# Norms with tokens on partitions, a spectrum mixed from PSUM and a reordered pass in a four-layer image network

### What is the reference?

```python
def _ln_t(v, eps=1e-5):                      # layer norm of a token, over its 96 channels
    m = jnp.mean(v, axis=-1, keepdims=True)
    s = jnp.var(v, axis=-1, keepdims=True)
    return (v - m) / jnp.sqrt(s + eps)

# _L1_conv_ref: norm of each token, similarities in a window, top 8, feed-forward
        x_n = x_flat / jnp.maximum(n, NORM_EPS)
        sims = jnp.einsum('bpc,bpwc->bpw', x_n, win_n)
        top_sim, top_idx = jax.lax.top_k(sims, K)
        wts = jax.nn.softmax(top_sim, axis=-1)
        agg = jnp.einsum('bpk,bpkc->bpc', wts, feats)
        x_ln = (x_flat - mu) / jnp.sqrt(var + LN_EPS) * ln_w + ln_b
        enhanced = agg + x_ln
        h = jax.nn.relu(jnp.einsum('bpc,dc->bpd', enhanced, w1) + b1)
        ffn = jnp.einsum('bpd,cd->bpc', h, w2) + b2
        out = enhanced + ffn

# _L2_attn_ref: Fourier transform over the tokens
        h = jax.nn.relu(_bn(jnp.einsum('bnc,hc->bnh', x, w1), ...))
        X = jnp.fft.fft(h, axis=1, norm='ortho')
        xr = jax.nn.relu(X.real * rd - X.imag * idg + rb)
        xi = jax.nn.relu(X.imag * rd + X.real * idg + ib)
        y = jnp.fft.ifft(xr + 1j * xi, axis=1, norm='ortho').real

# _L3_attn_ref: linear attention, six heads
        attn = jnp.einsum('bhnd,bhmd->bhnm', q, k) * D ** (-0.5)
        y = jnp.einsum('bhnm,bhmd->bhnd', attn, v)

# the whole
    x = _L0_conv_ref(x, ...)                 # expand 96 to 576, 5x5 depthwise, gate, project
    x = x + _L1_conv_ref(_gn(x), ...)
    t = _to_tokens(x)
    t = t + _L2_attn_ref(_ln_t(t), ...)
    t = t + _L2_ffn_ref(_ln_t(t), ...)       # fp8 operands, 96 to 384 to 96
    t = t + _L3_attn_ref(_ln_t(t), ...)
    t = t + _L3_ffn_ref(_ln_t(t), ...)
```

### Which lines change?

The layer norms and the norm of layer 1 are computed with tokens on partitions: TensorE transposes blocks of 98 (or 112) tokens into PSUM, VectorE takes `bn_stats` and `bn_aggr` of each block, ScalarE makes the reciprocal root for all blocks at once, VectorE and ScalarE scale four blocks each, TensorE transposes them back and ScalarE or VectorE copies the result. The keys and values of the linear attention are no longer formed for each token: the Gram matrix of the normalised tokens (with a column of ones) is multiplied by the key weights and by the value weights. The spectrum's real part is scaled by ScalarE, and VectorE adds the imaginary part straight from PSUM. GpSimd's norms go. The orders of gate, expansions, router, weight mixing and convolution steps change. Three constant matrices and their loads go, and the sign of the inverse transform's cosine matrix is turned.

```diff
...
+                    def turn_tokens(p, src, tag):
+
+                        for t in range(8):
+                            m = pe.transpose(p[0:KT, t // 4, (t % 4) * C:(t % 4 + 1) * C], src[:, t * KT:(t + 1) * KT],
+                                             cst["ident"][0:C, 0:C])
+                        m.then_inc(ready[tag + "_turned"], 1)
+
+                    def turn_back(p, src, ts, tag):
+
+                        for t in ts:
+                            m = pe.transpose(p[0:C, t // 4, (t % 4) * KT:(t % 4 + 1) * KT], src[:, t, 0:C],
+                                             cst["ident"][0:KT, 0:KT])
+                        m.then_inc(ready[tag + "_back"], 1)
...
+                        elif k in (1, 15):
+                            tag = "ffn0" if k == 1 else "ffn1"
+                            pe.wait_ge(ready[tag + "_scaled"], 1)
+                            pe.wait_ge(ready[tag + "_scaled_act"], 1)
+                            turn_back(PD, xt2, range(8), tag)
...
-                            centre("la", xw[:])
+                            turn_tokens(PD, xw[:], "la")
                         elif k == 7:
-                            variance("la")
-                        elif k in (8, 9):
-                            keys_values(k - 8)
+
+                            pe.wait_ge(ready["la_scaled"], 1)
+                            pe.wait_ge(ready["la_scaled_act"], 1)
+                            for t in range(8):
+                                m = pe.matmul(PD[0:C + 1, 0, 0:C + 1], xt2[:, t, :], xt2[:, t, :], start=(t == 0), stop=(t == 7))
+                            m.then_inc(ready["gram"], 1)
+                            turn_back(PD, xt2, range(4, 8), "la")
+                        elif k == 8:
+                            pe.wait_ge(ready["gram_kept"], 1)
+                            turn_back(PD, xt2, range(4), "la")
+                        elif k == 9:
+                            pe.wait_ge(ready["la_normed"], 1)
+                            pe.matmul(PD[0:C + 1, 1, 0:C], gram, cst["w_kv"][:, 0:C], start=True, stop=True)\
+                              .then_inc(ready["gram_k"], 1)
...
+                            pe.wait_ge(ready["la_normed"], 2)
+                            pe.wait_ge(ready["gram_k_kept"], 1)
+                            pe.matmul(PD[0:C, 0, 0:C], cst["w_kv"][:, C:2 * C], gram_k, start=True, stop=True)\
+                              .then_inc(ready["kv_sum"], 1)
...
-                    expand((4,))
+                    expand((4, 5))
                     excite(1)
-                    expand((5,))
+                    conv(16)
                     rest(0)
-                    expand((6, 7))
...
-                    expand((8,))
+                    expand((6, 7, 8))
...
-                        product(PC, cst["mean"][:], ln_t[:]).then_inc(ready["ln_var"], 1)
+                    conv(32)
+                    rest(1)
+                    conv(40)
+
+                    def turn_rows(src, tag):
+
+                        for t in range(NT):
+                            m = pe.transpose(PB[0:C, t // 4, (t % 4) * TT:(t % 4 + 1) * TT], src[:, t, :],
+                                             cst["ident"][0:TT, 0:TT])
+                        m.then_inc(ready[tag + "_back"], 1)
+
+                    if b:
+
+                        pe.wait_ge(ready["xn_t"], 1)
+                        turn_rows(xn_t, "xn")
                     rest(2)
...
+                    conv(43)
+                    if b:
+
+                        pe.wait_ge(ready["xn"], 2)
+                        pe.wait_ge(ready["vT"], 2)
                         for t in range(NT):
+                            if t == 2:
+                                pe.wait_ge(ready["xln_t"], 1)
+                                turn_rows(xln_t, "xln")
...
-                                conv(40 + 2 * t)
+                                conv(41 + 2 * t)
...
-                    conv(70)
+                    conv(69)
                     route(1)
+                    rest(6)
                     if b:
                         for n in (0, 1):
                             pe.wait_ge(ready["l1_relu"], n + 1)
                             m = product(PC, cst["l1_w2"][:, n, :], hs[:, n, :], start=(n == 0), stop=(n == 1))
                         m.then_inc(ready["l1_y"], 1)
-                    rest(6)
...
                         pe.wait_ge(ready["l1_out"], 1)
-                        product(PB, cst["centre"][:], xa[:]).then_inc(ready["fn_centred"], 1)
+                        turn_tokens(PC, xa[:], "fn")
...
-                    if b:
-                        pe.wait_ge(ready["fn_squared"], 1)
-                        product(PC, cst["mean"][:], sq[:]).then_inc(ready["fn_var"], 1)
                     conv(74)
                     rest(8)
+                    rest(9)
+                    conv(76)
+                    if b:
+
+                        pe.wait_ge(ready["fn_scaled"], 1)
+                        pe.wait_ge(ready["fn_scaled_act"], 1)
+                        turn_back(PB, xt, range(8), "fn")
+                    rest(10)
...
-                    rest(9)
-                    conv(78)
-                    rest(10)
-                    conv(82)
+                    rest(11)
+                    conv(80)
+                    rest(12)
...
-                            m.then_inc(ready["spectrum"], 1)
-                            if half_c == 0:
-                                rest(11)
-                    else:
-                        rest(11)
-                    rest(12)
-                    conv(86)
+                                m.then_inc(ready["spectrum"], 1)
                     rest(13)
-                    conv(CONV_STEPS)
+                    conv(84)
...
+                    conv(CONV_STEPS)
                     inverse(1)
-                    expand((0, 1))
+                    expand((0,))
+                    expand((1,))
+                    rest(15)
+                    expand((2,))
                     rest(16)
-                    expand((2, 3))
+                    expand((3,))
...
+                    def rstd(tag, steps, to, src):
+
+                        act.wait_ge(ready[tag + "_step"], steps)
+                        A(to, src, ACT.Ln, bias=eps5[0:src.shape[0], :]).then_inc(ready[tag + "_rstd"], 1)
                         act.wait_ge(ready[tag + "_rstd"], 1)
                         A(to, to, ACT.Exp, scale=-0.5).then_inc(ready[tag + "_rstd"], 1)
+
+                    def scale_tokens(tag, steps, to, p, r, nm):
+
+                        act.wait_ge(ready[tag + "_step"], steps)
+                        for t in range(4, 8):
+                            m = A(to[:, t, 0:C], p[0:KT, 1, (t - 4) * C:(t - 3) * C], ACT.Identity, scale=r[:, t:t + 1], bias=nm[:, t:t + 1])
+                        m.then_inc(ready[tag + "_scaled_act"], 1)
...
+                        if k in (6, 14):
+                            tag = "la" if k == 6 else "ffn1"
+                            rstd(tag, 2, r2[:], mv2[:, :, 1])
+                            scale_tokens(tag, 3, xt2, PD, r2, nm2)
+                        elif k in (1, 15):
+                            tag = "ffn0" if k == 1 else "ffn1"
+                            act.wait_ge(ready[tag + "_back"], 1)
+                            A(halves(xq[:]), pair(PD), ACT.Identity, saturate=False).then_inc(ready[tag + "_normed"], 1)
+                        elif k in (7, 8):
+                            if k == 7:
+                                act.wait_ge(ready["gram"], 1)
+                                A(gram, PD[0:C + 1, 0, 0:C + 1], ACT.Identity).then_inc(ready["gram_kept"], 1)
+                            act.wait_ge(ready["la_back"], k - 6)
+                            hf = 8 - k
+                            A(xl2[0:C, hf * HALF:(hf + 1) * HALF], PD[0:C, hf, 0:HALF], ACT.Identity).then_inc(ready["la_normed"], 1)
+                        elif k == 9:
+                            act.wait_ge(ready["gram_k"], 1)
+                            A(gram_k, PD[0:C + 1, 1, 0:C], ACT.Identity).then_inc(ready["gram_k_kept"], 1)
...
-                    keep("E", (6, 7))
-                    rest(0)
                     keep("C", (1,))
-                    keep("E", (8,))
+                    keep("E", (6, 7, 8))
                     act.preload_act_table_set(LN_EXP)
+                    if c:
+                        rstd("ffn0", 2, r2[:], mv2[:, :, 1])
...
+                    if c:
+                        scale_tokens("ffn0", 3, xt2, PD, r2, nm2)
+                    if b:
                         act.wait_ge(ready["v_turned"], 1)
-                        A(vT[:, 0:4, :], PC[0:TT, 0, 0:4 * C].rearrange("p (t c) -> p t c", c=C), ACT.Identity)
                         A(vT[:, 4:NT, :], PC[0:TT, 1, 0:(NT - 4) * C].rearrange("p (t c) -> p t c", c=C), ACT.Identity)\
                             .then_inc(ready["vT"], 1)
```

(197 more changed lines are left out.)

127 lines of the change are left out of this document (23 added, 104 removed).

### Where does the old version spend its time?

One profiled execution on the slowest core, in us unless ns is written; L12 is line 12 of the kernel. 1 busy time (PEld: TensorE's weight loads), 2 busy tenths in 40 slices (PEclk: granted clock), 3 DMA queues, 4 the chain that ended last, 5 costly groups with the idle time before them and its releaser, 6 DMA issues. The chain is left out here.

```text
span 8893.8 us, 120831 instructions
## 1 busy us (share of the span) xinstructions
PE 7759.5 (87%) x46336; PEld 4716.4 (53%) x46336; DVE 3567.9 (40%) x6949; ACT 3964.5 (45%) x7691; POOL 2961.9 (33%) x2830
## 2 busy tenths in 40 slices
PE   5888898898988988888988989889889888898896
PEld 3555555555555555555555555555555555555553
DVE  2344344443443443443444434434434444344342
ACT  2444444444444444444444444444444444444443
POOL 3333233333333333333333333333333333333330
PEclk9999999999999999999999999999999999999997
DMA  3212222222222222222222221222222222212220
GB/s 84 56 38 56 49 46 55 46 48 57 42 52 54 41 56 51 44 57 45 48 57 46 48 57 38 56 53 41 57 44 49 57 44 49 57 38 56 47 44 5
DMA packets 767137, 437.09 MB, mean 49 GB/s; under 512 B 376129, under 2 KB 754259, under 8 KB 766892
## 3 DMA queue, kind: packets, MB, share of 16 engines
q1 hardware_dynamic: 697458, 380.88, 21.0%
q10 hardware_dynamic: 69632, 55.59, 3.3%
HBM read 25.12 MB, written 19.27 MB: 5 GB/s over the span
## 5 line engine op out<-in xcount | busy, mean ns | idle before, releaser
L1262 POOL TENSOR_TENSOR wmat<-c_diag,kerg 128x320 f32<-128x320 f32 x2304 | 2187.0, 976 | 2207.3 <-PE PA L439 2166.5
L439 PE MATMUL PA<-hR,wmat 128*64 128x196 f32 x23040 | 2399.3, 358 | 398.4 <-PEq L1306 359.9
L439 PEld LDWEIGHTS PA<-hR,wmat 128*64 128x64 f32 x23040 | 1686.7, 147 | 1139.8 <-issue 795.2
L1271 POOL TENSOR_TENSOR xq<-xl,sq 96x784 fp8e5<-96x784 f32 x128 | 246.0, 1922 | 1900.2 <-ACT sq L832 1900.2
L779 ACT ACTIVATE accR<-PA 128x392 f32<-128x392 f32 x576 | 284.2, 493 | 1191.8 <-PE PA L439 1185.7
L622 PE MATMUL PC<-v 96*112 96x308 f32 (+2 forms) x896 | 387.1, 533 | 155.0 <-DVE big L1142 154.1
L798 ACT ACTIVATE accC<-accC,bn 128x784 f32<-128x784 f32 (+1 forms) x320 | 330.4, 1034 | 386.9 <-PEq L1306 203.2
L468 PE MATMUL PA<-xcur,c_exp_w 96*128 96x392 f32 x1024 | 416.7, 520 | 59.7 <-ACT h1p L785 59.6
L499 PE MATMUL PB<-accC,wps 128*96 128x448 f32 (+3 forms) x1280 | 464.8, 504 | 0.0
L837 ACT ACTIVATE room<-PD 128x784 f16<-128x784 f32 x384 | 312.8, 815 | 278.9 <-PE PD L412 278.9
L749 PE MATMUL PB<-c_idft,sq 99*96 99x393 f32 (+1 forms) x1024 | 429.9, 570 | 0.6 <-ACT sq L979 0.6
(11 more groups left out here) (203 smaller groups left out, 12080.2 us busy)
## 6 DMA issues: line engine op xcount, KB each, us to landing
hR<-h1p SPq DMA_DIRECT2D x768, 212.0 KB, 5.3
accC<-accR SPq DMA_DIRECT2D x512, 196.0 KB, 3.4
hR<-h1p ACTq DMA_DIRECT2D x256, 212.0 KB, 5.7
hR<-h1x SPq DMA_DIRECT2D x512, 53.0 KB, 2.0
kerg<-kernp SPq DMA_DIRECT2D x512, 50.0 KB, 2.3
xcur<-in_x SPq DMA_DIRECT2D x64, 294.0 KB, 3.5
out_dram<-xw SPq DMA_DIRECT2D x64, 294.0 KB, 2.6
accC<-accR SPq DMA_DIRECT2D x128, 98.0 KB, 2.6
```

The costliest lines, as they stand in the source:

```text
L439: ins = pe.matmul(PA[64 * t:64 * t + 64, bank("C", q), p % 2 * CW:(p % 2 + 1) * CW], wmat[:, p % WSLOTS, t, dx].rearrange("p c r -> p (c r ...
L1262: m = gp.tensor_tensor(wmat[:, p % WSLOTS, t], cst["diag"][:].unsqueeze(1).unsqueeze(3).to_broadcast([128, K5, GC, ROUT]), taps.unsqueeze( ...
```

### What were the times without the change?

| what | value |
|---|---|
| time, median of 3 runs | 8877.5 us (8859.55 to 8916.49) |
| profiled execution, own time | 8895.61 us |
| profiled execution, span | 8893.8 us |
| TensorE (PE) busy | 7759.5 us, 87% |
| VectorE (DVE) busy | 3567.9 us, 40% |
| ScalarE (ACT) busy | 3964.5 us, 45% |
| GpSimd (POOL) busy | 2961.9 us, 33% |
| granted TensorE clock, mean | 0.929 of full |

### What was predicted before the run?

The prediction took TensorE to set the pace (busy 7759.5 of 8893.8 us). It summed 8877.5 - 730 (TensorE work) - 148 (waits gone) + 320 (new waits) to about 8320 us, between 8110 and 8570.

### Faster or slower?

Slower: a run takes 1.0% more time than it did.

The changed kernel took 8978.7 us (median of 4 runs, 8929.2 to 9010.3), against 8870.2 us for the kernel before: a ratio of 1.0104, 95% interval 1.0053 to 1.0156. It is about 1% slower; 8320 us had been forecast. The kernel before had medians of 8870.2, 8892.6 and 8878.0 us in three sets of runs, so a difference of some 20 us between kernels of different sets means little.

A forecast was written before the change was run, and what follows sets the result against it.

The forecast's parts named there:

- the waits: TensorE's stops for other engines: 148 us to vanish, 320 us of new ones to arise.
- TensorE's own work: TensorE's queue over 64 images: 1412 us removed, 682 us added, net 730 us less.
- 320 new: New TensorE waits behind the longer norm chains: 5 us per image, 320 us in all.
- 148 gone: TensorE's waits for the clamped norms (74.0 us) and GpSimd's normalised tile (73.6), to lose their producers.
- before the second-layer output: TensorE's wait there behind the attention norm, put at 1 us per image.
- At the spectrum and elsewhere: Remaining new TensorE waits, at the spectrum and other places, put at 1 us per image together.
- The mixing before the Fourier stage: VectorE mixes weights (3.3 us), then needs 4.5, against about 5 of TensorE work: wait of 3 us per image.
- The removed groups: TensorE work taken out: full-width norm products (about 1112 us), keys and values (196.5), their sum (103.5): 1412 us.
- the added ones: TensorE work put in: 4992 transposes (about 535 us), Gram product (about 104), two small products (about 43): 682 us.
- The sign for the norms: The whole change was to make the kernel faster, by over 1% with chance 0.90.
- the rival: Long norm chains on VectorE and ScalarE stop TensorE, about 9090 us; slower by over 1% had chance 0.05.
- the forecast's own way to slower: Many small queued VectorE and ScalarE instructions stop TensorE 17 us per image at four norms and the mixing: about 9090 us.

### Why was the prediction wrong?

**The main cause.** The forecast was 8320 us and the kernel took 8979, 1% more than before. Half of the difference of 659 us is one stall that the forecast did not have. VectorE's queue stood 6.35 us per image (442.7 us in all, with 48.8 at the start) in front of the sum of the next image's pixels, waiting for its load, and TensorE then waited for the mask behind that sum (266.4 us, against 154.1 before). With the sum moved behind the masks, and nothing else, the changed kernel took 8646.4 us, 332 us less and 0.972 of before. The same move in the kernel before gave 19 us. With the norms on tokens kept and only the early order of expansions, gate and second convolution group put back, it took 8727.8 us.

**The step that failed: the waits, by what was left out of them.** The forecast looked for new waits only in the chains of the norms and the mixing, said that VectorE and ScalarE keep room, and put nothing on the reordered expansions. These feed the row moves, which share SyncE's issue queue with the image load. Packed together the two row moves pushed the load from 32.2 to 35.4 us into the pass and its landing from 3.5 to 5.6 us, while VectorE came to the sum 4.6 us earlier. A slack of 3.6 us became a wait of 6.3. VectorE was 49% busy: room in the average did not help the instruction at the head of the queue.

**The forecast's sum against the profile.** TensorE's own work was to fall by 730 us and fell by 387. Its waits were to grow by 172 us (320 new, 148 gone) and grew by 502. Both terms are off by about the same, and the stall is in both: with the sum moved, TensorE worked 250 us less (a higher clock) and stood 119 us less; with the old early order it worked 24 us less and stood 248 us less.

**The size of the new waits.** 5 us per image were forecast, 320 us. The waits that arose or grew in the changed kernel come to about 810 us, nearly 13 us per image, and about 330 us went instead of 148. Of single ones: before the second-layer output 1 us was forecast, and it is 174.1/64 = 2.7 us. The forecast looked at the length of the chain, and that was not what held it. With the statistics cut to one block of eight the wait stayed at 173.0, because the attention norm's root stands in ScalarE's queue behind the copy of a convolution result that TensorE has yet to finish: the aggregates were ready 1.43 us before the root started, and 3.04 us before it with one block. It is the same kind of fault as the pixel sum, read from the timelines; no run moved the root. The statistics themselves were cheaper than forecast: 1.42 us for eight and 0.64 for their aggregates, 2.06 together instead of 3. In front of layer 1 TensorE waited 86.2 us for the group norm's output and 94.2 for the normalised tokens, 2.8 us per image, where the forecast had at most a part of 1 us. At the spectrum and elsewhere 1 us was forecast, and the spectrum took 40.9/64 = 0.6.

**The mixing before the Fourier stage.** The forecast named this place rightly and put a wait of 3 us per image there. It was 1.3 us (80.2 in all) behind VectorE's stall, and 2.7 us (174.6 in all) once that stall was away, close to the forecast. The mixing in it was longer than thought: 3.3 us were taken from steps of 719 ns, but in its new place each step took 1253 ns, 4.28 us in all, while GpSimd works. Moving the mixing behind the folds took the kernel from 8646.4 to 8483.6 us, 163 less.

**TensorE's own work.** 730 us less were forecast, 387 measured. The removed groups were 1391 us (1412 forecast) and the added ones 854 (682 forecast), as a transpose cost 0.128 instead of 0.107 us and the Gram product 169.1 instead of 104. The other 150 us came in groups that the change left alone, and the clock fits them: it was granted at 0.896 on average instead of 0.929, so 1867 us of the span were at 1.2 GHz instead of 1265. With both moves the clock was 0.932 and TensorE's busy time 7097.6 us, 662 less than before, close to the forecast term.

**What the clock was worth.** It was not the main cause. With 28 unread products per image in the waits, the clock rose from 0.896 to 0.926 and TensorE's other work fell by 280 us, but the time stayed at 8990 us, most of the gain going into the wait for the scaled tokens (80.2 to 236.7 us). With the old early order the clock stayed at 0.900 and the time fell by 251 us. Only where the stall was gone too did a faster clock show in the time. The Trainium skill, in TensorE: Matmul & The Clock Gate, Part 1, says that "the default state is throttled, and activity releases the throttle"; the trace agrees in that the unread products alone raised the clock from 0.896 to 0.926, and the time did not follow.

**What held.** The sign for the norms was right once the stall and the mixing were away: the changed kernel with these two groups of instructions moved is 4.4% faster than before (0.9561, interval 0.9534 to 0.9587). It still is 164 us above the forecast. TensorE works 662 us less there, not 730, and stands 250 us more, not 172; the waits for the second-layer output (174.3) and in front of layer 1 (86.4 and 94.4) are unchanged in it.

**Was it the norm chains?** That was the rival, and the forecast's own way to slower, with 17 us per image. In part it came true: at the ends of the chains TensorE waited 174.1, 94.2, 80.2, 53.7 and 52.2 us, 454 in all or 7.1 us per image. But they did not turn the result. Seven eighths of the layer norms' statistics taken away saved 68 us and left the wait for the mask at 267.4 us, and the two moves brought the kernel below the one before with every chain in place. What the scaling and the copies of the chains cost by themselves was not measured.

### What carries over to other kernels?

Before a producer is moved later, follow what it feeds through the issue queue: the transfers behind it, their landing, and the first instruction in an engine's queue that waits for them. An instruction that waits for a transfer and whose result is needed late belongs behind the work that others wait for. A lighter engine may make this worse, as it reaches such a wait sooner. The same goes for a short step in the middle of a chain, as the norm's root on ScalarE: behind a copy that waits for another engine it starts when that copy can, however fast the steps before it are. And a higher clock is worth time only where no other engine's stall follows.

### What did the runs show of the hardware?

- A VectorE instruction with two inputs in SBUF (128x480, float32) took 719 ns in the kernel before and 1253 ns when GpSimd built matrices or added a bias to the tokens at the same time (all 192 of them, 1240 to 1267 ns); moved to a quieter place it was 727 ns on average and 719 in the median. GpSimd was slowed too: two matrices took 2.60 us there, 1.78 us elsewhere:

```profile
4231.81 1.06 POOL L1380 TENSOR_SCALAR enh<-x,bnf 96x784 f32<-96x784 f32 x1 [7.89 <-DVE x L1274]
4232.84 2.60 POOL L1356 TENSOR_TENSOR wmat<-c_diag,kerg 128x320 f32<-128x320 f32 x2
4239.54 1.78 POOL L1356 TENSOR_TENSOR wmat<-c_diag,kerg 128x320 f32<-128x320 f32 x2 [4.10 <-PE PA L449]
```

  The Trainium skill, in SBUF — State Buffer, section "SBUF: two separate sides", says that the two engines share a port pair as an exclusive lock, taken also by a VectorE instruction with two SBUF inputs against a GpSimd one that reads SBUF. The trace agrees that both are slowed; it does not show who holds what.
- Eight small DMAs of the second row move took 5.6 us to land when they were issued 0.9 us behind the first move, and 2.0 us when 6.0 us lay between; the image load issued behind them took 5.6 instead of 3.5 us.
- `bn_stats` of 96 columns from PSUM took 252 ns and `bn_aggr` 154 ns in the mean of one; eight in a row, which overlap, ran in 1.42 and 0.64 us.
